# Layer 2 of a graph network: gate sums moved from ScalarE to VectorE, more rows fetched by ScalarE's queue

**Profile.** One profiled execution on the slowest core, in us unless ns is written; L12 is line 12 of the kernel. 1 busy time (PEld: TensorE's weight loads), 2 busy tenths in 40 slices (PEclk: granted clock), 3 DMA queues, 4 the chain that ended last, 5 costly groups with the idle time before them and its releaser, 6 DMA issues.

```text
span 6437.2 us, 95601 instructions
## 1 busy us (share of the span) xinstructions
PE 4094.3 (64%) x22393; PEld 3114.3 (48%) x22393; DVE 2957.2 (46%) x9884; ACT 1578.8 (25%) x5791; POOL 3575.8 (56%) x3826
## 2 busy tenths in 40 slices
PE   4898994545555545454555488757788888887322
PEld 2445554544444444444444344424566666666321
DVE  7998764544444444444445533433333333332211
ACT  5554443222222222222223211121011111110000
POOL 5355535555555555555555366645566666655544
PEclk7899997766666676667667788878899999997655
DMA  3244434444444444444444355544111111111111
GB/s 105 88 134 134 136 123 144 126 127 127 129 124 125 123 127 124 124 124 123 121 127 135 126 178 168 172 129 141 41 44 44 44 45 45 44 42 43 42 49 34
DMA packets 334895, 672.74 MB, mean 105 GB/s; under 512 B 85000, under 2 KB 186188, under 8 KB 324860
## 3 DMA queue, kind: packets, MB, share of 16 engines
q0 software_dynamic: 152192, 362.26, 20.0%
q1 hardware_dynamic: 172524, 299.49, 13.8%
q10 hardware_dynamic: 9616, 4.86, 0.3%
HBM read 545.57 MB, written 113.38 MB: 102 GB/s over the span
## 4 chain that ended last, share of the span: by engine, by line
SPq 41%; issue 25%; PE 20%; DVE 7%; another core or an unknown queue 3%; ACT 2%; DMA 1%; DVEq 0%; ACTq 0%; POOL 0%
SPq L1548 30%; PE ps L2853 9%; SPq L1544 7%; PE ps L2838 3%; SPq L1568 2%; PE ps L2748 2%; PE ps L2818 2%; PE ps L2811 1%; DVE tmp L2147 1%; PE ps L2697 1%; SPq L1564 1%; DVE oneh L2056 1%; ACT h L1806 1%; PE ps L2760 1%
## 5 line engine op out<-in xcount | busy, mean ns | idle before, releaser
L1627 POOL DMA_INDIRECT rows<-tab_rel,third x1169 | 1145.5, 980 | 856.3 <-PE ps L2811 349.9
L1627 POOL DMA_INDIRECT rows<-tab_hp,idx_src x1092 | 1046.2, 958 | 786.2 <-PE ps L2814 375.2
L2876 PE MATMUL ps<-third 128*128 128x128 f32 x3126 | 660.5, 377 | 1125.9 <-issue 679.2
L2876 PEld LDWEIGHTS ps<-third 128*128 128x128 f32 x3126 | 570.0, 273 | 1207.0 <-issue 726.0
L1627 POOL DMA_INDIRECT rows<-tab_h,idx_src x790 | 773.4, 979 | 660.6 <-PE ps L2818 331.0
L1878 ACT ACTIVATE turned_words<-turned_words 128x128 f32<-128x128 f32 x1563 | 463.3, 297 | 1619.7 <-DVE turned_words L2192 815.2
L2853 PE MATMUL ps<-third,h 128*128 128x385 bf16 (+1 forms) x3626 | 781.8, 344 | 105.7 <-issue 58.1
L2177 DVE TENSOR_SCALAR third<-third,win_node 128x512 f32<-128x512 f32 x391 | 200.4, 512 | 1139.5 <-DMA third<-dst_flat 1107.4
L2811 PE MATMUL ps<-oneh,rows 128*128 128x128 f32 x2406 | 391.0, 314 | 447.2 <-DMA rows<-key 216.2
L2811 PEld LDWEIGHTS ps<-oneh,rows 128*128 128x128 f32 x2406 | 350.6, 223 | 499.8 <-issue 353.7
L1627 POOL DMA_INDIRECT third<-tab_hp,idx_src x432 | 414.8, 960 | 307.9 <-PE ps L2814 146.2
(11 more groups left out here) (306 smaller groups left out, 5820.9 us busy)
## 6 DMA issues: line engine op xcount, KB each, us to landing
third<-dst_flat SPq DMA_DIRECT2D x390, 256.0 KB
third<-tab_hp SPq DMA_DIRECT2D x3712, 1.0 KB
cnt_d<-h SPq DMA_DIRECT2D x37, 1568.0 KB
h<-cnt_d SPq DMA_DIRECT2D x37, 1568.0 KB
key<-tab_rel SPq DMA_DIRECT2D x3328, 0.5 KB
tab_rel<-third SPq DMA_DIRECT2D x49, 512.0 KB
third<-tab_hp ACTq DMA_DIRECT2D x1408, 1.0 KB
rows<-tab_rel,third POOLq DMA_INDIRECT x1169
```

What stands on the lines that cost most here:

```text
L1627: pool.indirect_dma_start(out=to[:, t, 0:n], out_offset=None, in_=table[:, :], in_offset=bass.IndirectOffsetOnAxis(ap=idx[:, col:col + 1], ...
L2876: last = pe.matmul(ps_t[sl][:, t * P:(t + 1) * P], onehT[:, sl, t * P:(t + 1) * P], pwin[:, st["v"] % 2, :], start=True, stop=True)
```

**Timings so far.**

| what | value |
|---|---|
| median of 3 runs | 6451.17 us (6433.67 to 6457.06) |
| the profiled execution: time, span | 6439.34 us, 6437.2 us |
| busy share of the span: TensorE, VectorE, ScalarE, GpSimd | 64%, 46%, 25%, 56% |
| layer 2: first and last sigmoid | 1023.9 us, 3563.8 us |
| 1400 to 3800 us: mean DMA share | 42% to 45% |
| last row fetched by ScalarE in layer 2, by SyncE | 3402.9 us, 3480.7 us |
| chain of waits over the span, SyncE's queue | 41% |

**Computes.**

```python
theta = x[dst] - x[src]
w = jax.nn.sigmoid(jax.nn.relu(theta @ W1 + b1) @ W2 + b2)
w_theta = w * theta
agg = jax.ops.segment_sum(w_theta, dst, num_segments=n_nodes)
indeg = jax.ops.segment_sum(jnp.ones((dst.shape[0], 1), x.dtype), dst, num_segments=n_nodes)
return agg + indeg * (x @ W4 + b4)
```

**Modification.** The four activations with accumulators leave ScalarE. In their place VectorE makes the four sums of a group with one reduction over 128x512 (a new plan entry, `gate_sums`, behind the one-hot of the group before). ScalarE fetches a single tile in 16 groups from group 23 on, eight rows a turn (23 tiles), where it fetched one in 33 from group 39 on, four rows a turn (11 tiles); GpSimd gathers the 12 tiles less. In layer 2 the gates and the row fetches of both queues now stand at the end of a turn, behind the fetch of the destinations. Layer 4 keeps its order. The second burst in a turn that the code now allows is not used (`bursts` is 1 everywhere).

```diff
-SINGLES = {1: (("sp", 14, 13, 12, 0), ("act", 39, 33, 4, 2)), 3: (("sp", 14, 11, 12, 0), ("act", 42, 33, 4, 4))}
+SINGLES = {1: (("sp", 14, 13, 12, 0, 1), ("act", 23, 16, 8, 2, 1)), 3: (("sp", 14, 11, 12, 0, 1), ("act", 42, 33, 4, 4, 1))}
...
-            def single_rows(g):
+            def single_rows(g, burst=0):
                 for who in singles:
-                    load, lead = pace[who]
+                    load, lead, bursts = pace[who]
+                    if burst >= bursts:
+                        continue
                     for j, at in enumerate(singles[who]):
-                        r0 = (g - (at - lead + (-P // load) - 1)) * load
+                        r0 = ((g - (at - lead + (-P // (load * bursts)) - 1)) * bursts + burst) * load
...
+            def gate_sums(g):
+                n_z[g] = s_z.up()
+                plan.append(("gate_sums", dict(g=g, hid=n_hid[g], gate=n_gate.get(g - 2, 0))))
+
             def gates(g):
-                n_z[g], n_gate[g] = s_z.up(), s_gate.up()
+                n_gate[g] = s_gate.up()
...
-                steps = ((1, expand), (4, scatter), (2, hidden), (2, gates), (0, gather), (0, fetch_window), (3, onehot),
-                         (0, onehot_t))
+                steps = ((1, expand), (4, scatter), (2, hidden), (0, gather), (0, fetch_window), (3, onehot),
+                         (2, gate_sums), (2, gates), (0, onehot_t))
...
-                    single_rows(g0 + turn)
+                    if layer != 1:
+                        single_rows(g0 + turn)
...
                         step(g0 + turn - behind)
+                    if layer == 1 and step == gates:
+                        single_rows(g0 + turn)
...
-                    act.wait_ge(s_hid.handle, st["hid"])
-                    if st["gate"]:
-                        act.wait_ge(s_gate.handle, st["gate"])
-                    for t in range(m):
-                        v = hid[:, sl, t * P:(t + 1) * P]
-                        last = act.activation(v, v, ACT.Copy, accum_out=zed[:, sl, t:t + 1])
-                    last.then_inc(s_z.handle, 1)
                     act.wait_ge(s_z.handle, st["z"])
...
+                elif kind == "gate_sums":
+                    m, sl = tiles[st["g"]], st["g"] % 2
+                    dve.wait_ge(s_hid.handle, st["hid"])
+                    if st["gate"]:
+                        dve.wait_ge(s_gate.handle, st["gate"])
+                    dve.tensor_reduce(out=zed[:, sl, 0:m], in_=hid[:, sl, 0:m * P].rearrange("p (t f) -> p t f", f=P), axis=AXX, op=ALU.add
+                                      ).then_inc(s_z.handle, 1)
```

More of the change, by code:

```diff
@@ L864, in plan_edges @@
             singles, pace, single_of, single_full, n_moved = {}, {}, {}, {}, {}
-            for who, first, step, load, lead in SINGLES.get(layer, ()):
+            for who, first, step, load, lead, bursts in SINGLES.get(layer, ()):
                 singles[who] = list(range(g0 + first, ng - 8, step))
-                pace[who] = load, lead
+                pace[who] = load, lead, bursts
                 single_of.update((g, (who, j)) for j, g in enumerate(singles[who]))
-            def single_rows(g):
+            def single_rows(g, burst=0):
                 for who in singles:
-                    load, lead = pace[who]
+                    load, lead, bursts = pace[who]
+                    if burst >= bursts:
+                        continue
                     for j, at in enumerate(singles[who]):
-                        r0 = (g - (at - lead + (-P // load) - 1)) * load
+                        r0 = ((g - (at - lead + (-P // (load * bursts)) - 1)) * bursts + burst) * load
                         if 0 <= r0 < P:
@@ L882, in single_rows @@
                                                              offsets=s_rowoff.value if r0 == 0 else 0)))
-                        if lead and g == at - lead:
+                        if lead and g == at - lead and burst == 0:
                             single_copy(at)
@@ L1227, in plan_edges @@
                 credit += per_turn
+                second = layer in SINGLES
                 while credit > 0:
@@ L1233, in plan_edges @@
                     credit -= cost
+                    if second and credit < per_turn / 2:
+                        single_rows(g0 + turn, 1)
+                        second = False
+                if second:
+                    single_rows(g0 + turn, 1)
             for tail in tails:
```

**Effect.** The edit cost 0.56% of the run time.

The changed kernel takes 6485.32 us (median of 10 runs, 6463.87 to 6498.19) against 6449.17 us for the kernel before beside it (10 runs, 6430.67 to 6458.56). The ratio is 1.0056, with a 95% interval from 1.0039 to 1.0072: slower by 36 us.

What follows compares the result with a forecast made beforehand. The prediction took SyncE's queue to bound layer 2 and, with its rows unchanged in number and the other terms off that path or 0 to 5 us, summed to about zero: 6450 us, range 6385 to 6520 us.

Steps and rivals of the forecast that it cites:

- What bounds the layer: Layer 2: SyncE's queue, always issuing, is the bound; VectorE spends 793 us of 1800 waiting for its fetches.
- a new place of the rows in the turn: SyncE's queue, layer 2: the same number of rows only shifts within a cyclic turn, counted as zero.
- What ScalarE's rows cost: Layer 2: ScalarE's extra rows could lengthen SyncE's held-up bursts, counted as 0 to 5 us of loss.
- strongest way to the slower side: Eight rows hold up ScalarE's own queue, gates come late: 0.3 us a turn, about 6570 us; chance of slower 0.27.
- The prediction's rival: Hold-up depends on all rows in flight; eight hold up ScalarE's own queue: about 6570 us, chance of slower 0.27.
- What the sums' move gives: ScalarE, off the path: four activations of 0.297 us a turn lost, four row issues at 0.35 us gained, about even.
- GpSimd's relief: GpSimd loses 12 gathers and a gap, some 15 us, but waits for TensorE's slots: 0 to 5 us counted.
- case for the faster side: SyncE's held-up bursts come from GpSimd's gathers and get rarer: about 6400 us; chance of over 0.5% faster 0.26.
- VectorE's reduction: VectorE gains one pass over 128x512, at most 0.69 us, in a turn of which it idles about half.

**Why the prediction was wrong.**

All ratios are to the kernel before, run beside the variant on the same chip. A burst is the twelve row DMAs that SyncE issues in a turn, from the start of the first issue to the end of the last.

**The main cause.** The change is slower because ScalarE's 1536 extra row DMAs lengthen the bursts of row DMAs on SyncE's queue, which paces layer 2. With ScalarE's tiles alone changed in the kernel before (23 tiles in bursts of eight for 11 in bursts of four), it became slower by 1.13% (interval 0.91 to 1.34%), about 74 us on a chip where it took 6539 us. Moving the sums to VectorE gives 0.45% back (0.26 to 0.65%, measured with ScalarE's old tiles). Multiplied, 1.0113 x 0.9955 = 1.0067; the whole change measured 1.0056 (1.0039 to 1.0072).

**What bounds the layer: right.** The prediction said that SyncE's queue is always issuing and sets the pace. In the kernel after it waits for another engine or for its own rows 16 us of 1800, while VectorE waits 658 us for its fetches. It was right too that a new place of the rows in the turn costs nothing: the new order alone measured 0.9996 (0.9978 to 1.0014).

**What ScalarE's rows cost: the step that failed.** The prediction counted "0 to 5 us of loss" for four row issues more a turn. It measured about 74 us, or 0.048 us for each of 1536 rows. Even the 1408 rows that ScalarE had before are not free: with none of them the kernel was at a ratio of 0.9894 against 0.9955 with them, 40 us, 0.028 us a row. The evidence that the prediction leaned on was one burst of SyncE that took 9.92 us after ScalarE's last row. That shows that long bursts have another cause as well, and says nothing of what rows add. The count over all 290 bursts of the layer shows it: bursts over 7 us went from 79 to 70, and those under 4.5 us fell from 111 to 62.

The trace of the kernel before already held the answer. Of 117 bursts in whose first 3.4 us ScalarE issued no row, 62 took under 4.5 us (mean of all 117: 5.47 us); of 115 in which it issued four or more, 31 did (mean 6.67 us). After the change it was 23 of 35 with no row (mean 5.12 us), and 9 of 110 with seven or more (mean 6.39 us). Every variant falls into one of two camps:

| variant | ScalarE's tiles | bursts under 4.5 us | mean us | that execution, us | ratio of all runs |
|---|---|---|---|---|---|
| first chip: no ScalarE tiles, sums on VectorE | 0 | 121 | 5.88 | 6466.99 | 0.9894 |
| first chip: old tiles, sums on VectorE | 11 | 104 | 6.04 | 6512.13 | 0.9955 |
| first chip: the change, rows in their old place | 23 | 51 | 6.33 | 6602.67 | 1.0073 |
| first chip: new tiles alone, sums on ScalarE | 23 | 39 | 6.36 | 6623.79 | 1.0113 |
| second chip: old tiles, sums on ScalarE, new order | 11 | 110 | 5.89 | 6415.34 | 0.9996 |
| second chip: old tiles in eights, sums on VectorE | 11 | 93 | 5.98 | 6433.54 | 0.9976 |
| third chip: old tiles, sums on both | 11 | 103 | 6.04 | 6538.05 | 0.9983 |
| third chip: 23 tiles' rows fetched, none copied | 23 | 51 | 6.26 | 6600.11 | 1.0072 |
| beside the change: the kernel before | 11 | 111 | 5.99 | 6439.34 | 1 |
| the change | 23 | 62 | 6.12 | 6481.35 | 1.0056 |

The number of short bursts goes with the number of ScalarE's tiles: 93 to 121 with 11 or none, 39 to 62 with 23. The means come from one execution each, so they are to be held against the time of that execution, on one chip. There, 290 times the difference of the means, the time by which all bursts together got longer, comes within 12 us of the difference in time in each of these pairs:

| from, to | bursts, us | time, us |
|---|---|---|
| no ScalarE tiles, old tiles | 46 | 45 |
| old tiles, the change with rows in their old place | 84 | 91 |
| the latter, new tiles alone | 9 | 21 |
| new order, old tiles in eights | 26 | 18 |
| sums on both, rows fetched and none copied | 64 | 62 |
| the kernel before, the change | 38 | 42 |

**The rivals of this cause.** It is not the 128 KB copy into the slot that goes with every tile, nor the gathers that GpSimd no longer makes: with the rows of all 23 tiles fetched, none copied, and all 23 gathered by GpSimd as well, the ratio was 1.0072. It is not the place of the rows in the turn: in the old place 1.0073. It is not late gates, which the prediction named as its strongest way to the slower side: VectorE waits 1.6 us for gates in the kernel after. A share may go to the bursts of eight: the 11 old tiles fetched in eights gave 0.9976 (0.9960 to 0.9991) against 0.9955 (0.9935 to 0.9974) in fours, intervals that overlap; 23 tiles against 11, both in eights, are clear of noise (1.0056 against 0.9976). The prediction's rival had the right subject, rows in flight that hold each other up, on the wrong queue: ScalarE's bursts are held up (2.66 us flowing, 7.71 us held), but it is SyncE's that the layer waits for. The Trainium skill, DMA: Bandwidth & Descriptors, section "Issuing engines are not separate DMA queues", states that DMAs started by ScalarE, SyncE and GpSimd end on the same 16 DMA engines and interleave, and that starting them from several engines saves only the time to initiate them. The traces agree as far as the two queues are not independent, and add that the initiation itself gets longer. In which unit they meet, no run here shows.

**What the sums' move gives: the second step that failed.** The prediction called ScalarE's work "about even" and off the path, zero. With the old tiles and the new order, moving the sums gave 0.45%, about 29 us; with the new tiles, 1.0073 against 1.0113, the same 0.4%, though these two intervals just touch (1.0053 to 1.0093, 1.0091 to 1.0134). The order of the steps gives nothing (0.9996 alone). With the four activations put back on ScalarE, the sums still made by VectorE, most of the gain was gone (0.9983, interval 0.9967 to 0.9999, which touches that of the run without them), so the relief of ScalarE is the likely source and not a proven one. Why an engine that is off the path pays is open. The mean burst was 6.04 us with the activations and without, but in executions on different chips; on one chip, with 23 tiles, 9 of the 21 us between two executions lay in SyncE's bursts.

**GpSimd's relief: not measured alone, and nothing against it.** It was counted at 0 to 5 us. GpSimd waited 306 us for slots after the change and 266 us before, in 1800 us; and the run with 23 gathers more than the change has, and none of ScalarE's rows, was the fastest of all. The prediction's case for the faster side, that bursts are held up by GpSimd's gathers and get rarer with them, fits what the traces show beside each other (see the last section), but 12 gathers fewer gave back nothing that shows.

**VectorE's reduction: right.** Estimated at up to 0.69 us, measured 0.678 us, in gaps in which VectorE waited for SyncE. The Trainium skill, VectorE: DVE Perf Modes, section "The perf-mode tier table (the rule you actually need)", lists this reduction among the operations with no faster mode. The trace does not contradict that: the reduction took 678 ns, against 507 ns for the one-source comparison over the same 128x512 values at line 2185.

Two mis-sized terms of opposite sign, +74 us and -29 us, were each taken for about zero. That they partly cancel is luck, and it is why the time came out only 35 us above the forecast of 6450 us and inside its range; the forecast of no change missed a small and real loss.

**What to carry to other kernels.**

When one queue paces a stage, work shifted to another queue is not free because that queue has time to spare: price what it does to the issue times of the pacing queue, and do so over all its bursts, since one slow burst without company proves nothing about the rest. Sorting the bursts of the trace before by what the other queue did in their first microseconds showed the cost ahead of any run. Offloading single rows from a gather that itself waits bought nothing here: the kernel was fastest with none of ScalarE's rows at all (1.06% faster). And where a change has a cost and a gain in one, measure each alone: the sums' move without the new tiles was 0.45% faster.

**What the runs showed of the hardware that was not expected.**

- A DMA issue of one 1 KB row takes about 0.32 us in SyncE's queue when it flows (3.80 us for 12), 0.35 us in ScalarE's (1.40 us for 4), and up to some 0.9 us each over a whole burst of SyncE (9.87 to 11.03 us for 12) when held up. Other issuers lengthen it: with ScalarE issuing 8 rows a turn, only 39 to 62 of 290 bursts stayed under 4.5 us, against 93 to 121 with 11 tiles or none.
- ScalarE's queue is held up in the same way and at the same time, in bursts of eight (7.71 us). Bursts of four went through at 1.40 us beside a burst of SyncE held up for 11.03 us, and were held up elsewhere (4.29 us). Over 0.8 us a row were 5 of 352 fours before and 15 of 368 eights after; whether the length of the burst or the number of rows decides this is open.
- GpSimd's gathers go with it as well. In layer 2 of the trace before, the mean time from one row issue of SyncE to the next within a burst was 0.90 us where GpSimd had issued gathers back to back for the 3 us ahead (1034 cases), and 0.34 us where it had issued none (167 cases). In the run with none of ScalarE's rows it was 0.84 us and 0.34 us, so the hold-up does not need them. Where no gather ran, a row of ScalarE in the microsecond ahead made no difference in the trace before (0.33 us with, 0.34 us without). That is what lies beside each other in traces; no run here changed the gathers alone.
